# Lightning attention: scores of both pairs in four banks, a tile ahead, and TensorE's work in blocks of one kind

**Profile.** One profiled execution on the slowest core, in us unless ns is written; L12 is line 12 of the kernel. 1 busy time (PEld: TensorE's weight loads), 2 busy tenths in 40 slices (PEclk: granted clock), 3 DMA queues, 4 the chain that ended last, 5 costly groups with the idle time before them and its releaser, 6 DMA issues.

```text
span 907.2 us, 11725 instructions; the slowest of 8 cores (898.2 to 907.2 us)
## 1 busy us (share of the span) xinstructions
PE 805.6 (89%) x4055; PEld 415.9 (46%) x4084; DVE 566.4 (62%) x1706; ACT 323.6 (36%) x669; POOL 294.9 (33%) x231
## 2 busy tenths in 40 slices
PE   5879888888979989899999998887899979999876
PEld 2447446666658434344433333344344334444343
DVE  0686699999986764752342365668888443632566
ACT  2243623343330011013343362354455753323223
POOL 0002267777764771841000500301000013434320
PEclk9999999999999999999999999989999998999989
DMA  8300600000000600003000042134022000000200
GB/s 245 67 0 1 203 1 2 1 1 2 1 1 1 199 1 0 1 1 120 1 0 1 4 78 31 27 68 65 2 69 90 1 2 0 0 1 0 74 20 6
DMA packets 16628, 31.56 MB, mean 35 GB/s; under 512 B 4926, under 2 KB 13486, under 8 KB 15150
## 3 DMA queue, kind: packets, MB, share of 16 engines
q1 hardware_dynamic: 15802, 30.72, 13.0%
q0 software_dynamic: 768, 0.10, 0.1%
HBM read 28.91 MB, written 1.70 MB: 34 GB/s over the span
## 4 chain that ended last, share of the span: by engine, by line
PE 59%; DVE 24%; issue 8%; POOL 5%; DMA 2%; ACT 2%; SPq 0%; POOLq 0%; DVEq 0%; ACTq 0%
PE banks L1566 6%; PE banks L1581 5%; DVE work L961 4%; PE banks L2365 4%; DVE late_weights L2206 3%; PE banks L2409 3%; PE banks L2366 3%; PE banks L2002 3%; PE banks L1980 3%; PE banks L1961 3%; PE banks L675 2%; PE banks L661 2%; DVE work L1028 2%; PE banks L1173 2%; PE banks L1209 2%
## 5 line engine op out<-in xcount | busy, mean ns | idle before, releaser
L1054 POOL TENSOR_TENSOR work<-work 128x1024 f32<-128x1024 f32 x62 | 119.4, 1957 | 54.3 <-DVE work L1032 38.9
L2206 DVE TENSOR_REDUCE late_weights<-banks 128x1 f32<-128x512 f32 (+3 forms) x192 | 94.9, 549 | 15.9 <-PE banks L1963 12.4
L2028 ACT ACTIVATE work<-banks 128x1024 f32<-128x1024 f32 (+3 forms) x96 | 73.5, 809 | 58.3 <-PE banks L1982 43.5
L961 DVE SCALAR_TENSOR_TENSOR work<-banks,work 128x1024 f32<-128x1024 f32 x64 | 76.7, 1213 | 15.9 <-PE banks L739 13.7
L1632 ACT ACTIVATE work<-banks,expert_weights 128x512 f32<-128x512 f32 x68 | 46.3, 685 | 93.1 <-PE banks L1566 93.1
L1566 PE MATMUL banks<-xT,expert_weights 128*128 128x512 f32 x136 | 75.1, 637 | 0.7 <-ACT work L1632 0.7
L243 POOL TENSOR_TENSOR rstd<-variance_eps,constants 128x4 f32<-128x4 f32 (+1 forms) x17 | 16.9, 996 | 180.1 <-DVE variance_eps L227 180.1
L2330 POOL DMA_DIRECT2D work<-late_weights x24 | 12.6, 530 | 178.8 <-DVE late_weights L2203 138.4
L675 PE MATMUL banks<-constants,work 128*128 128x128 f32 x512 | 67.6, 275 | 2.6 <-DVE expert_weights L975 2.6
L675 PEld LDWEIGHTS banks<-constants,work 128*128 128x128 f32 x512 | 59.9, 142 | 17.3 <-issue 7.0
L1961 PE MATMUL banks<-work 96*128 96x512 bf16 (+3 forms) x192 | 57.4, 336 | 7.4 <-DVE late_weights L2231 3.2
(11 more groups left out here) (349 smaller groups left out, 1555.9 us busy)
## 6 DMA issues: line engine op xcount, KB each, us to landing
expert_weights<-in_e_w SPq DMA_DIRECT2D x2, 2176.0 KB
late_weights<-in_t_tw SPq DMA_DIRECT2D x1, 2048.0 KB, 9.9
work<-split_q SPq DMA_DIRECT2D x32, 64.0 KB
expert_weights<-in_t_tw SPq DMA_DIRECT2D x1, 2048.0 KB, 8.6
work<-split_k SPq DMA_DIRECT2D x8, 192.0 KB
expert_weights<-in_e_wg SPq DMA_DIRECT2D x1, 1152.0 KB, 7.2
expert_weights<-in_e_wu SPq DMA_DIRECT2D x1, 1152.0 KB, 12.2
expert_weights<-in_e_wd SPq DMA_DIRECT2D x1, 1152.0 KB, 12.7
```

Source lines behind the costliest of these rows:

```text
L961: dve.scalar_tensor_tensor(out=weights, in0=net.pairs[(2, 0)[h % 2]][:, :], scalar=8.0, in1=weights, op0=ALU.is_gt, op1=ALU.mult).then_inc ...
L1054: return engine.tensor_tensor(out=e, in0=bc(fx[:, h, :], 2, PKEYS), in1=bc(ed[:, PH + h, :], 1, PKEYS), op=ALU.mult)
L2028: act.activation(self.e[:, n % 2, 2 * pair:2 * pair + 2, lo:GW], net.pairs[2 + pair][:, :].rearrange("p (q t) -> p q t", q=2)[:, :, lo:GW] ...
L2206: dve.reduce_max(self.m[:, r, 2 * it + half, h:h + 1], bank[:, 0:width], AX.X).then_inc(net["f_unit_read"], 1)
```

**Starting point.**

| | us |
|---|---|
| time, median of 3 runs (lowest, highest) | 910.62 (909.47, 911.92) |
| the profiled execution, slowest core (core 2) | 907.2 |
| spans of the 8 cores in it | 898.2 to 907.2 |
| group 0: first scores, first Wo matmul | 315.69, 346.68 |
| group 1: first scores, first Wo matmul | 375.08, 409.47 |
| filler matmuls (L164) at each group's start | 1.04 each time |
| busy over the span: TensorE, VectorE, ScalarE, GpSimd | 805.6, 566.4, 323.6, 294.9 |

**Reference program.**

```python
def _lightning_attn(q, k, v, slopes, chunk):        # 16 heads of 64, 4 key/value heads, chunk 128
    ...
    def step(kv, inp):
        qi, ki, vi = inp
        scores = jnp.einsum('bhtd,bhsd->bhts', qi, ki) * mask
        o = jnp.einsum('bhts,bhsd->bhtd', scores, vi) + jnp.einsum('bhtd,bhde->bhte', qi * q_dec, kv)
        kv = blk_dec * kv + jnp.einsum('bhtd,bhte->bhde', ki * k_dec, vi)
        return (kv, o)
    ...
x = _layernorm(x + _L1_attn_ref(x, L1_attn_Wq, L1_attn_Wk, L1_attn_Wv, L1_attn_Wo), axis=-1)
```

**Change tried.** The scores of pair 0 go to banks 4 and 5, those of pair 1 to banks 0 and 1, and both pairs are made together, one tile ahead. TensorE's order in a tile becomes: products with the state of both pairs, outputs of both pairs, additions, scores of the next tile. In tile 4, the first of group 1, the outputs come first and the products with the state last (`late`). VectorE fades the state after all four decays instead of between them. The filler matmuls (`keep_clock`) between the first tile's scores and outputs are gone.

```diff
--- before.py
+++ after.py
@@ -1097,6 +1097,7 @@
     ORDER = (8, 9, 0, 1, 2, 3, 4, 5, 6, 7)
     COPIED = (2, 4)
     BACK, STATS, APPLY, FORTH, TURN = (1, 0), (2, 1), (4, 3), 6, 8
+    SCORES = (4, 0)
 
     def __init__(self, net):
         self.net = net
@@ -1143,28 +1144,19 @@
                 if p == self.TURN:
                     self.turn_keys(pe, g)
             pe.wait_ge(net["l_vk_copied"], self.COPIED[g] + 1)
+            self.scores(pe, g * GT)
             for k in range(GT):
                 t = g * GT + k
-                for pr in range(NKV // 2):
-                    if k == 0:
-                        pe.wait_ge(net["l_rotated"], 10 * g + 9)
-                        pe.wait_ge(net["l_summed"], 10 * g + 2 + 4 * (pr + 1))
-                    if t or pr:
-                        pe.wait_ge(net["l_decayed"], t * NKV + 2 * pr)
-                    for half in range(2):
-                        rows = slice(half * HD, half * HD + HD)
-                        pe.matmul(bank[4 + half], self.k[rows, pr, k * P:(k + 1) * P],
-                                  self.q[rows, pr * 4:pr * 4 + 4, k * P:(k + 1) * P], start=True, stop=True) \
-                          .then_inc(net["l_scores"], 1)
-                    if pr == 0 and t % 8 != 7:
-                        self.added(pe, t)
-                    if pr and k == 0:
-                        net.keep_clock(pe, 3, 4)
-                    if pr:
-                        self.output(pe, t, 0)
-                    elif k:
-                        self.output(pe, t - 1, 1)
-            self.output(pe, g * GT + GT - 1, 1)
+                late = t % 8 and k == 0
+                if t % 8 and not late:
+                    self.from_state(pe, t, late)
+                self.output(pe, t, late)
+                if t % 8 != 7:
+                    self.added(pe, t)
+                if late:
+                    self.from_state(pe, t, late)
+                if k + 1 < GT:
+                    self.scores(pe, t + 1)
             if n >= 2:
                 pe.wait_ge(net["y_ready"], n - 1)
             for c in range(8):
@@ -1235,25 +1227,52 @@
                            start=True, stop=True)
         mm.then_inc(net["l_added"], 1)
 
-    def output(self, pe, t, pr):
-
-        net = self.net
-        k = t % GT
-        first = t % 8 == 0
-        if t:
-            pe.wait_ge(net["l_o_copied"], 2 * (t - 1) + pr + 1)
-        if not first:
+    def scores(self, pe, t):
+
+        net = self.net
+        g, k = divmod(t, GT)
+        for pr in range(NKV // 2):
+            if k == 0:
+                pe.wait_ge(net["l_rotated"], 10 * g + 9)
+                pe.wait_ge(net["l_summed"], 10 * g + 2 + 4 * (pr + 1))
+            if t:
+                pe.wait_ge(net["l_decayed"], (t - 1) * NKV + 2 * pr + 2)
+            for half in range(2):
+                rows = slice(half * HD, half * HD + HD)
+                pe.matmul(net.bank[self.SCORES[pr] + half], self.k[rows, pr, k * P:(k + 1) * P],
+                          self.q[rows, pr * 4:pr * 4 + 4, k * P:(k + 1) * P], start=True, stop=True) \
+                  .then_inc(net["l_scores"], 1)
+
+    def from_state(self, pe, t, late):
+
+        net = self.net
+        for pr in range(2):
+            if not late:
+                pe.wait_ge(net["l_o_copied"], 2 * (t - 1) + pr + 1)
             pe.wait_ge(net["l_qd"], t - t // 8)
             pe.wait_ge(net["l_state"], t - t // 8)
             for m in range(4):
-                pe.matmul(net.bank[6 + pr][:, m * P:(m + 1) * P], self.state[:, t % 2, pr * 4 + m, :],
-                          self.qd[:, t % 2, pr * 4 + m, :], start=(m == 0), stop=False, skip_group_check=True)
-        pe.wait_ge(net["l_decayed"], t * NKV + 2 * pr + 2)
-        for half in range(2):
-            kv = 2 * pr + half
-            mm = pe.matmul(net.bank[6 + pr][half * HD:half * HD + HD, :], self.v[:, k, kv * HD:(kv + 1) * HD],
-                           self.s[:, kv, :], start=first, stop=True, skip_group_check=True)
-            mm.then_inc(net["l_out"], 1)
+                mm = pe.matmul(net.bank[6 + pr][:, m * P:(m + 1) * P], self.state[:, t % 2, pr * 4 + m, :],
+                               self.qd[:, t % 2, pr * 4 + m, :], start=(not late and m == 0), stop=late,
+                               skip_group_check=True)
+                if late and m >= 2:
+                    mm.then_inc(net["l_out"], 1)
+
+    def output(self, pe, t, late):
+
+        net = self.net
+        k = t % GT
+        for pr in range(2):
+            if t and (late or t % 8 == 0):
+                pe.wait_ge(net["l_o_copied"], 2 * (t - 1) + pr + 1)
+            pe.wait_ge(net["l_decayed"], t * NKV + 2 * pr + 2)
+            for half in range(2):
+                kv = 2 * pr + half
+                mm = pe.matmul(net.bank[6 + pr][half * HD:half * HD + HD, :], self.v[:, k, kv * HD:(kv + 1) * HD],
+                               self.s[:, kv, :], start=bool(late or t % 8 == 0), stop=not late,
+                               skip_group_check=True)
+                if not late:
+                    mm.then_inc(net["l_out"], 1)
 
     def act(self, act, ch):
 
@@ -1308,14 +1327,13 @@
                 t = g * GT + k
                 for kv in range(NKV):
                     i = t * NKV + kv
-                    if kv == 2:
-                        self.update_fade(dve, ch, t)
                     dve.wait_ge(net["l_scores"], i + 1)
                     if t:
                         dve.wait_ge(net["l_out"], i - 3)
-                    dve.tensor_tensor(out=self.s[:, kv, :], in0=net.bank[4 + kv % 2],
+                    dve.tensor_tensor(out=self.s[:, kv, :], in0=net.bank[self.SCORES[kv // 2] + kv % 2],
                                       in1=self.decay[:, kv * 4:kv * 4 + 4, :].rearrange("p a b -> p (a b)"),
                                       op=ALU.mult).then_inc(net["l_decayed"], 1)
+                self.update_fade(dve, ch, t)
                 self.update_add(dve, ch, t)
 
     def update_fade(self, dve, ch, t):
```

**Outcome.** New time over old: 0.9889, so faster.

The changed kernel takes 900.53 us (900.34 to 901.99) against 910.99 us for the kernel before beside it: a ratio of 0.9889, 95% interval 0.9875 to 0.9902, so 10.5 us or 1.1% faster. A few executions of these kernels take some per cent longer, with a lower granted clock on one die; the medians count them, the ratios and their intervals do not.

A forecast was written before the change was run, and what follows sets the result against it. TensorE was taken as the limit in Lightning's tiles, fed unevenly through a GpSimd loop. Waits and filler gone, 4.8 us, plus 1.7 us from blocks of one kind in a row made 6.5 us: 904.1 us, range 900.5 to 908.5.

The forecast's parts named there:

- TensorE is the limit, held back by a loop through GpSimd: Lightning's steady tile: repeats every 9.03 us against 7.40 of TensorE blocks; additions idle 1.35 to 1.64 us behind GpSimd.
- VectorE and GpSimd fit under TensorE in the new order: Lightning's tiles: GpSimd has 5.7 us of work in 7.4, VectorE 2.6 + 1.2 + 1.4, also below 7.4.
- Waits and filler together bring 4.8 us: Lightning's groups: group 0 ends at about 345.5 instead of 346.68, group 1 at 405.9 instead of 409.47; 4.8 us saved.
- Blocks of one kind in a row bring 1.7 us: TensorE, eight tiles: part of the 0.2 us by which a block exceeds 0.86 us of matmul is hidden, 1.7 us.
- The clock might fall at the groups' starts: Groups' starts: without filler matmuls TensorE idles near 2 us, and the granted clock, 1.00 before, falls to half.
- the rival to the forecast: Half clock for about a tile in each group adds some 15 us: 919 us; strongest way to slower, slower 0.06.

**Why the prediction was right, and which term was too small.**

The forecast was 904.1 us, range 900.5 to 908.5, faster; the time is 900.53 us, ratio 0.9889 (0.9875 to 0.9902), 0.03 us inside the edge of the range. Direction and mechanism held; one term of the sum, the time saved by blocks of one kind in a row, was 1.7 us where some 4.4 were measured.

**The main cause.** Lightning's two groups of four tiles went from 65.40 to 55.43 us on a core with full clock, 9.97 us, nearly all of the kernel's 10.5. About half is waiting for GpSimd that is gone: with the old order left as it was and only GpSimd's decayed values made ahead of qd, the two groups took 60.12 us. The other half is mostly TensorE's own time, some 4.4 us: the same matmuls in an order that changes the form of the array three times per tile instead of seven. The filler matmuls (2.1 us) and the wait for qd at group 1's start (1.2 us) are gone too, and the groups' starts wait 2.8 us longer for queries and decays. A steady tile was 9.03 us, of which 7.40 were blocks of matmuls; it is 6.63 us, all blocks.

- *TensorE is the limit, held back by a loop through GpSimd.* Right. The prediction read that qd waits for the last output of a tile, takes 3.40 us, is followed by 2.32 us of decayed values, and that the additions wait for these, 1.35 us in one tile of group 1 and 1.64 in the next. Taking that wait away alone gave 5.28 us, about as much as the 5.1 us of waits in the trace.
- *VectorE and GpSimd fit under TensorE in the new order.* Right. In steady tiles TensorE waited for neither, even at 6.63 us per tile instead of the 7.40 supposed.
- *Waits and filler together bring 4.8 us.* Right in size: TensorE's idle time fell by 3.5 us (7.7 to 4.2) and 2.1 us of filler are gone, 5.6 together. The filler by itself is worth less than its 2.1 us, since part of it lay in the wait for the first decays: put back into the new order, it made the groups 56.18 us, 0.75 more. One item in the sum was a loss: the additions of a group's first tile used to lie in the wait for the second pair's queries, which grew from 0.70 to 1.76 us in group 0. With the additions put between each tile's two outputs 1.2 us came back, out of the wait for the first decays.
- *Blocks of one kind in a row bring 1.7 us.* Here the step failed. The prediction saw that a block exceeds 0.86 us of matmul by 0.2 us but put the saving at 1.7 us over eight tiles, about one such excess per tile. A steady tile has four changes of form fewer, and saved 7.40 - 6.63 = 0.77 us, that is 0.19 for each; over both groups TensorE's busy time without the filler fell by some 4.4 us. Of these 2.05 come from state products and outputs: with these two alternating by pair again the groups were that much longer. The excess was on every row, 1.01, 1.06, 1.08 and 1.09 us for blocks of 0.86; it only had to be multiplied by the number of changes of form that go. That the time still fell inside the range, by 0.03 us, is owed to the range's width.
- *The clock might fall at the groups' starts.* It did, more mildly than the rival to the forecast said. In the profiled execution core 2 lost some 1.1 us in each group and cores 4 and 6 in one (cores 0 and 1 lost 0.1 and 0.2 us), against the 15 us of that rival; in the kernel before, no core lost any. TensorE stood idle for 1.7 us ahead of the second pair's scores, against 0.70 us before. The clock fell too when the filler was put back: the filler stands behind that gap and not in it, and on the two cores where the clock fell, it ran at the lower clock already (1.89 us instead of 1.04).

**What a block's excess is.** With all else as in the changed kernel and state products and outputs alternating by pair again, two outputs cost 1.01 us each instead of 1.87 together, and two state blocks 1.09 each instead of 1.98 together: the tile took 6.98 us instead of 6.63. With the additions moved between the two outputs, also one block more, the tile stayed at 6.63 us. Outputs and additions both use the array as 128 rows x 64 columns; scores use 64 rows x 128 columns, state products all 128 x 128. The time goes where the form changes.

The weight loads (PEld, overlapping the matmuls) show it as well, in a tile of the changed kernel, group 1 of core 2:

```profile
392.69 0.20 PEld L1271 LDWEIGHTS banks<-work 128*64 128x64 f32 x4
...
394.03 0.14 PEld L1224 LDWEIGHTS banks<-work 128*64 128x64 f32 x2 [0.28 <-issue]
```

The outputs (L1271) follow state products of another form, and their first load begins only at 392.69, with their first matmul. The additions (L1224) follow outputs of their own form, and their first load begins 0.43 us ahead of their first matmul at 394.46. The Trainium skill, page "TensorEngine Tiling (Array Packing)", section Key Properties, says: "Changing tiling mode (not just tile) drains the TensorE". This case's traces agree, and put 0.15 to 0.23 us on it.

**Why the banks.** The order of blocks could not be had with two banks for the scores. With the second pair's scores sent back to banks 4 and 5, TensorE waited 1.37 to 1.82 us for VectorE in each tile of group 1 behind the first, that group took 34.14 us instead of 28.31, and the kernel was slower than before the change, ratio 1.0073 (1.0046 to 1.0099); part of that is a lower granted clock, which the kernel with the old order did not have there.

Two parts of the account are read from the traces and were not run by themselves: the 0.42 us per tile from scores made together (1.92 instead of 2 x 1.06) and additions behind outputs (0.86 instead of 1.08), and the 1.2 us wait for qd at the start of group 1, which the changed kernel's trace no longer has.

**What to carry to other kernels.**

Where the bounding engine is TensorE, list its blocks in one period of the loop with what each costs and what its matmuls alone would cost; where the array's form (rows x columns) changes between blocks, each change had a price of some 0.2 us here, to be multiplied by its count, and blocks of the same form may be put side by side even if they are different operations. For a wait that goes round through another engine, look first whether that engine does things in the wrong order: exchanging two operations on GpSimd gave half of the gain of this rewrite. Before an order is turned round, look what lay in the gaps at the start of a loop, since that work has to go somewhere else.

**What the runs showed of the hardware that was not expected.**

A change of the array's form cost TensorE 0.15 us (128 x 128 to 128 x 64, outputs: 1.01 against 0.86) to 0.23 us (to 128 x 128, state products: 1.09 against 0.86), and a wait on a semaphore that is already satisfied, between two blocks of one form, costs nothing that shows: with the additions between them, the second pair's outputs still took 0.86 us. The granted clock fell behind an idle gap of 1.7 us on some cores and not on others in the same execution, 0.72 over 6 us on core 2 and 1.00 on core 5. In the profiled executions of the changed kernel and of the three variants of it with four banks for the scores this happened at 13 of 64 group starts, at a cost of 1.0 to 1.7 us each; with a gap of 0.70 us at the same place, in the two kernels with the old order, at none of 32. Gaps of 1.64 us in the middle of a group did not bring it down in the kernel before. Why the same gap takes it down on one core and not on another stays open.
